# Four graph layers over eight graphs: unrolled, with both feed-forward products in fp16 parts

### What does this kernel compute?

```python
x = _layernorm(x + _L0_gnn_ref(x, adj, ...))          # graph attention, ELU
x = _layernorm(x + _L1_gnn_ref(x, adj, ...))          # the three layers below
x = _layernorm(x + _L2_gnn_ref(x, adj, ...))          # graph attention, ELU
x = _layernorm(x + _L3_gnn_ref(x, ..., adj))          # graph attention, softmax over columns
# in _L1_gnn_ref, for l in range(3):
    attn = softmax(where(mask, leaky(si[:, :, None] + sj[:, None, :] + attn_b[l]), -inf))
    h = layernorm(x + einsum('bij,bjd->bid', attn, x), g1[l], beta1[l])
    ff = gelu(h @ W1[l] + b1[l], approximate=False) @ W2[l] + b2[l]     # 256 -> 1024 -> 256
    x = layernorm(h + ff, g2[l], beta2[l])
```

### What does the change do?

The loop is written out: one timetable spans eight graphs, the last steps of a pair stand in the first slot of the next pair, and nothing is cleared between pairs. W1 and W2 are both split into fp16 parts, in slots 1, 4 and 6 of the first pair instead of the prologue, and are stored for later pairs. In the feed-forward tiles ScalarE computes Gelu twice, in fp32 and in fp16; VectorE subtracts them to get the low part. The second product becomes three fp16 matmuls per 128 nodes, the one with the low part one tile later. Masks of the next pair's second graph are made in slot 10.

```diff
+FFN_RING = 6
+GRAPHS = 8
-SLOTS = [(g, passes) for passes in ROUNDS for g in range(2)]
+PAIR = [(g, passes) for passes in ROUNDS for g in range(2)]
+SLOTS = [(b + g, passes) for b in range(0, GRAPHS, 2) for g, passes in PAIR]
...
+    "weights_first": [
+        ("weight", (0, 1), "D4 A4"),
+        ("weight", (0, 2), "D10 A10"),
+    ],
+    "weights_next": [
+        ("weight", ("{l}", 1), "D1 A1"),
+        ("weight", ("{l}", 2), "D9 A9"),
+    ],
...
-        w2 = sb("w2", [P, KC, D], F32)
+        w2h, w2l = sb("w2h", [P, KC, D], F16), sb("w2l", [P, KC, D], F16)
...
+        ph, pl = sb("ph", [P, FFN_RING, HALF], F16), sb("pl", [P, FFN_RING, HALF], F16)
...
                     def contract(T, n):
-                        s = T % RING
-                        pe.wait_ge(p_made, T + 1)
+                        s = T % FFN_RING
+                        pe.wait_ge(p_made, p_count(T))
                         for c in range(HC):
                             if k == 0:
                                 wait_accumulator(T, half, c)
-                            last = pe.matmul(acc[:, c, 0:D], p32[:, s, c * P:(c + 1) * P], w2[:, k, :],
-                                             start=(k == 0), stop=(k == KC - 1))
+                            for i, wt in enumerate((w2h, w2l)):
+                                pe.matmul(acc[:, c, 0:D], ph[:, s, c * P:(c + 1) * P], wt[:, k, :],
+                                          start=(k == 0 and i == 0), stop=False)
+                        if k >= 1:
+                            contract_low(T - 1, k - 1)
+                        if k == KC - 1:
+                            contract_low(T, k)
+
+                    def contract_low(T, k):
+                        s = T % FFN_RING
+                        pe.wait_ge(pl_made, pl_count(T))
+                        for c in range(HC):
+                            last = pe.matmul(acc[:, c, 0:D], pl[:, s, c * P:(c + 1) * P], w2h[:, k, :],
+                                             start=False, stop=(k == KC - 1))
                         last.then_inc(tile_done, 1)
...
                     # ScalarE, feed-forward tile
                             act.activation(p32[:, s, :], vu[:, T % 2, :], ACT.Gelu, bias=bias, scale=1.0 / WSCALE).then_inc(p_made, 1)
+                            if T >= FFN_RING and PASSES[(T - FFN_RING) // TILES][1] == "ffn":
+                                act.wait_ge(tile_done, T - FFN_RING + 1)
+                            act.activation(ph[:, T % FFN_RING, :], vu[:, T % 2, :], ACT.Gelu, bias=bias, scale=1.0 / WSCALE).then_inc(p_made, 1)
...
                     # VectorE, feed-forward tile
                         if kind == "ffn":
+                            dve.wait_ge(p_made, p_count(T))
+                            if T >= FFN_RING and PASSES[(T - FFN_RING) // TILES][1] == "ffn":
+                                dve.wait_ge(tile_done, T - FFN_RING + 1)
+                            dve.tensor_tensor(pl[:, T % FFN_RING, :], p32[:, T % RING, :], ph[:, T % FFN_RING, :], ALU.subtract).then_inc(pl_made, 1)
                             return
...
-            clear_semaphores()
-
-        emit(False, 0, 0)
-        with nc.Fori(0, B // 2) as pair_no:
-            emit(True, pair_no, (pair_no + 1) % (B // 2) if B > 2 else 0)
+        emit()
```

More of the change, by code:

```diff
@@ L48 @@
     "tr_ps": ("P", {"tr": 2}), "tr_made": ("A", {"tr": 2}), "tr_lo": ("D", {"tr": 2}),
+    "w_hi": ("A", {"weight": 1}), "w_lo": ("D", {"weight": 1}),
     "wh_ps": ("P", {"proj": 1}), "wh_made": ("A", {"proj": 1}),
@@ L397 @@
         ("rr", (5,), "A15 P13"),
+        ("mask>", (0,), "D7.5"),
+        ("mask>", (1,), "D8"),
+        ("mask>", (2,), "D8.5"),
+        ("mask>", (3,), "D9"),
+        ("mask>", (4,), "D9.5"),
+        ("mask>", (5,), "D10"),
+        ("mask>", (6,), "D10.5"),
+        ("mask>", (7,), "D12"),
     ],
@@ L468, in planned @@
     for step, rest, places in PLAN[name]:
-        ahead = step.endswith(">")
-        steps.append(((step.rstrip(">"), NEXT if ahead else g, *(fill(x) for x in rest)),
-                      {p[0]: float(p[1:]) for p in places.split()}))
+        graph = g + 2 if step.endswith(">") else g
+        if graph < GRAPHS:
+            steps.append(((step.rstrip(">"), graph, *(fill(x) for x in rest)), {p[0]: float(p[1:]) for p in places.split()}))
     return steps
@@ L484, in background @@
 def background(k):
-    g = 1 - SLOTS[k][0]
+    pair, k = divmod(k, len(PAIR))
+    g = 2 * pair + 1 - PAIR[k][0]
     if 3 <= k <= 6:
[L488 to L491, removed]
-AHEAD = ("maskT", "tr", "proj", "split", "rows", "t", "s8", "max", "row_term", "mean", "rr")
[L498 to L514, removed]
@@ new lines, in background @@
+        weights = planned("weights_next", g, l=k // 2 - 1) if pair == 0 and k in (4, 6) else []
+        return weights + planned("slots_3_to_6", g, a=(k - 1) // 2 + 1, l=(k - 3) // 2)
+    if k == 0 and pair == 0:
+        return planned("slot_0", g)
+    if k in (0, len(PAIR) - 1):
+        g = g if k else g - 2
+        ahead = [((s[0], g + 2, *s[2:]) if s[0] in AHEAD else s, at_) for s, at_ in planned("slot_11", g)]
+        return [(s, at_) for s, at_ in ahead if s[1] < GRAPHS]
+    steps = planned(f"slot_{k}", g)
@@ new lines, in background, with timetable @@
+    if pair == 0 and k == 1:
+        steps += planned("weights_first", g)
+    return steps
+AHEAD = ("maskT", "tr", "proj", "split", "rows", "t", "s8", "max", "row_term", "mean", "rr")
+def timetable(engine):
+    first = [x for c in range(8) for x in (("mask", 0, c), ("maskT", 0, c))]
+    for half in range(2):
+        first += [("tr", 0, 0, half)] + [("proj", 0, 0, c) for c in range(4 * half, 4 * half + 4)]
+    first += [x for half in range(2) for x in (("split", 0, 0, half), ("rows", 0, 0, half), ("t", 0, 0, half),
+                                               ("s8", 0, 0, half), ("max", 0, 0, half, tuple(range(8))))]
+    first += [("row_term", 0, 0), ("mean", 0, 0), ("rr", 0, 0)]
+    parts = {"mask": "D", "maskT": "PA", "tr": "PA", "proj": "PA", "split": "D", "rows": "PA",
+             "t": "PA", "s8": "PA", "max": "D", "row_term": "D", "mean": "PAD", "rr": "PA"}
+    table, start = [(-1.0, s) for s in first if engine in parts[s[0]]], 0
@@ L517, in timetable @@
         start += TILES * len(passes)
-    table += [(start + at_[engine], s) for s, at_ in planned("tail", 1) if engine in at_]
+    table += [(start + at_[engine], s) for s, at_ in planned("tail", GRAPHS - 1) if engine in at_]
     return sorted(table, key=lambda entry: entry[0])
@@ L565, in build @@
     R = D + 2
-    assert (NC, HC * P, KC, L, B % 2) == (8, HALF, 8, LAYERS, 0)
+    assert (NC, HC * P, KC, L, B) == (8, HALF, 8, LAYERS, GRAPHS)
     ctx = ExitStack()
@@ L595, in pair @@
         def pair(name, shape, dt):
-            return [sb(f"{name}{g}", shape, dt) for g in range(2)]
+            return [sb(f"{name}{g}", shape, dt) for g in range(2)] * (GRAPHS // 2)
         x_cur, x_in = pair("x_cur", [P, NC, D], F32), pair("x_in", [P, NC, R], F32)
@@ L613, in build @@
         yT = sb("yT", [P, DC, N], F32)
-        yTh, yTl = sb("yTh", [P, DC, N], F16), sb("yTl", [P, DC, N], F16)
+        yTh, yTl = (yT[:, k, :].bitcast(F16).rearrange("p (c n) -> p c n", c=DC) for k in range(2))
+        ph, pl = sb("ph", [P, FFN_RING, HALF], F16), sb("pl", [P, FFN_RING, HALF], F16)
         adj_sb = sb("adj_sb", [P, 2, N], I32)
@@ L764, in build @@
[L764 to L777, removed]
+         spr_made, rr_ps, rr_made, v_ps, x_made, p_made, pl_made, tile_done, acc_free, elu_min, elu_exp, var_made, rstd_made,
@@ L778, in at, with emit @@
+         ln_made, hb_made, r3_made, l3_copy, w_in, w_hi, w_lo, w_out, dve_step, stored_0, stored_1) = sems
+        adj_loaded, x_loaded, stored = (adj_loaded_0, adj_loaded_1), (x_loaded_0, x_loaded_1), (stored_0, stored_1)
+        def emit():
+            tables = {e: timetable(e) for e in "DAPG"}
+            counts = {}
+            for name, (engine, signals) in SIGNALS.items():
                 value = 0
@@ L780, in at @@
                     value += signals.get(s[0], 0)
-                    if s == step:
-                        return value
-                raise KeyError(step)
+                    if s[0] in signals:
+                        counts[name, s] = value
+            def at(sem, *step):
+                return counts[sem.name, step]
             def chunk_free(q, c):
@@ L793, in emit, with p_count, pl_count @@
             score_tiles = [T for T in range(ALL_TILES) if PASSES[T // TILES][1] == "att"]
+            score_index = {T: A for A, T in enumerate(score_tiles)}
+            def p_count(T):
+                return sum(1 if PASSES[t // TILES][1] == "att" else 2 for t in range(T + 1))
+            def pl_count(T):
+                return sum(PASSES[t // TILES][1] == "ffn" for t in range(T + 1))
             def moving(g, a):
@@ L799, in run, with halves_of @@
             def run(engine, tile, step):
```

(165 more changed lines are left out.)

14 lines of the change are left out of this document (5 added, 9 removed).

### Where does the old version spend its time?

How to read it: one execution, slowest core, us unless ns; L and a number is a source line. 1 busy time by engine, 2 the same in 40 slices (tenths; PEclk the granted TensorE clock), 3 DMA queues, 4 the chain that set the end, 5 groups by cost and what they waited for, 6 DMA issues and landing times. The chain is left out here.

```text
span 3910.8 us, 47827 instructions
## 1 busy us (share of the span) xinstructions
PE 3422.5 (88%) x16332; PEld 2461.9 (63%) x16520; DVE 2714.3 (69%) x8324; ACT 1368.2 (35%) x2385; POOL 291.2 (7%) x214
## 2 busy tenths in 40 slices
PE   2789999998689999998867999999876899999986
PEld 1466766666466777666645677666654667766665
DVE  2587676786567767778648767678765877667865
ACT  2333333334343333333433333333443333333344
POOL 0001100100000101010000001011000001101000
PEclk9899999999899999999989999999998999999998
DMA  4200000010110000010020000001002000000101
GB/s 158 76 1 1 22 1 33 1 33 9 51 50 1 1 22 14 20 33 1 22 87 1 1 22 1 33 1 33 1 22 87 1 1 22 1 33 1 33 1 33
DMA packets 52866, 94.14 MB, mean 24 GB/s; under 512 B 5984, under 2 KB 38144, under 8 KB 52608
## 3 DMA queue, kind: packets, MB, share of 16 engines
q1 hardware_dynamic: 52608, 90.89, 7.0%
HBM read 79.35 MB, written 11.53 MB: 23 GB/s over the span
## 5 line engine op out<-in xcount | busy, mean ns | idle before, releaser
L1040 PE MATMUL acc<-feat,p 128*128 128x258 f32 x4096 | 1017.6, 395 | 36.8 <-DVE e L1386 20.3
L1040 PEld LDWEIGHTS acc<-feat,p 128*128 128x128 f32 x4096 | 804.5, 198 | 204.8 <-issue 51.7
L1465 DVE SCALAR_TENSOR_TENSOR xt<-s_row,n8t,vu 128x512 f32<-128x512 f32 x768 | 561.3, 746 | 456.1 <-PE vu L1019 227.5
L1181 ACT ACTIVATE p<-xt,st 128x512 f32<-128x512 f32 x640 | 454.2, 723 | 1136.3 <-DVE xt L1465 1126.9
L1090 PE MATMUL acc<-w,p 128*128 128x256 f32 x3072 | 726.6, 379 | 6.8 <-DVE x_cur L1382 5.3
L1090 PEld LDWEIGHTS acc<-w,p 128*128 128x128 f32 x3072 | 582.6, 190 | 117.1 <-issue 9.0
L1293 DVE CUSTOM_DVE_ANT_0 junk<-t_row,mask 128x512 bf16<-128x512 f32 x656 | 412.6, 688 | 184.5 <-ACT t_row L1148 184.0
L1014 PE MATMUL vu<-maskT,ident_big 128*128 128x512 fp8e4 x768 | 301.7, 393 | 185.4 <-DVE xt L1465 108.5
L1202 POOL TENSOR_TENSOR rstd<-vare,neg_half 128x4 f32<-128x4 f32 x160 | 178.5, 1116 | 3504.7 <-DVE vare L1344 3504.7
L1190 ACT ACTIVATE p<-vu,b1c 128x512 f32<-128x512 f32 x384 | 262.6, 684 | 305.7 <-PE vu L1077 304.0
L1063 PE MATMUL acc<-feat,p 128*128 128x256 f32 x1024 | 260.7, 401 | 48.5 <-DVE feat L1404 38.8
(11 more groups left out here) (147 smaller groups left out, 3634.5 us busy)
## 6 DMA issues: line engine op xcount, KB each, us to landing
adj_sb<-in_adj_dram SPq DMA_DIRECT2D x72, 512.0 KB, 4.3
w<-in_L_gnn_W_dram SPq DMA_DIRECT2D x12, 1024.0 KB, 8.2
x_in<-in_x_dram SPq DMA_DIRECT2D x9, 1024.0 KB, 6.0
out_dram<-x_cur SPq DMA_DIRECT2D x16, 512.0 KB, 2.9
w1h<-w_split SPq DMA_DIRECT2D x12, 512.0 KB, 3.3
w1l<-w_split SPq DMA_DIRECT2D x12, 512.0 KB, 4.3
x_cur<-in_L_gnn_W_dram SPq DMA_DIRECT2D x3, 1024.0 KB, 10.2
w_split<-yTh SPq DMA_DIRECT2D x2, 512.0 KB, 2.6
```

Source lines behind the costliest of these rows:

```text
L1040: last = pe.matmul(acc[:, c, 0:R], p32[:, s, c * P:(c + 1) * P], moving(g, a)[:, j, :], start=(j == 0), stop=(j == NC - 1 and a not in (0, ...
L1181: act.activation(p32[:, s, :], xt[:, A % RING, :], ACT.Exp, bias=t_j).then_inc(p_made, 1)
L1465: dve.scalar_tensor_tensor(out=xt[:, A % RING, :], in0=s8_row[g][:, half * HALF:(half + 1) * HALF], scalar=n8t[g][:, j:j + 1], in1=vu[:, T ...
```

### How long did it take before?

| what | value |
|---|---|
| profiled execution, its own time | 3912.43 us |
| its span in the trace | 3910.8 us |
| TensorE busy | 3422.5 us (88%) |
| VectorE busy | 2714.3 us (69%) |
| ScalarE busy | 1368.2 us (35%) |
| granted TensorE clock, mean | 0.963 |
| second product, L1090, 3072 fp32 passes | 726.6 us busy |
| Gelu of a tile, L1190, 384 times | 684 ns each |
| fp16 low part of the features, L1256 on VectorE, 128x512 | 686 ns each |

### Faster or slower?

Change in run time: +3.1%.

The changed kernel takes 4030.06 us, median of four runs (4029.36 to 4032.67), against 3911.36 us of the kernel before: a ratio of 1.0306, 95% interval 1.0288 to 1.0324. It is slower by 119 us; 146 us faster was forecast.

What follows compares the result with a forecast made beforehand. TensorE was taken to pace the feed-forward passes, with VectorE's order eating most of their saving. 3911 us less 50 in the passes and 96 outside gave 3765 us, 8 times in 10 between 3690 and 3835.

Steps and rivals of the forecast that it cites:

- the matmuls: Second product of the feed-forward tiles: twelve fp16 matmuls take 1.3 us against 1.72, 0.42 us less per tile, 161 us over 384.
- everything outside the passes: Boundaries, last round and prologue, outside the feed-forward passes: together 96 us saved.
- TensorE's first aggregation: Prologue, 31 us of matmuls in 95: losing its three weight splits saves about 30 us.
- The gap at each boundary between two pairs: End of a loop round: of about 27 us some 22 go at each of three boundaries, 66 us.
- The last column passes: Last round: its preparation of a next graph goes, saving 15 us.
- Three attention stretches of the first pair: First pair: six weight splits placed there give back 15 us of the gain.
- The last two terms: Last round's dropped preparation of a next graph, 15 us saved; six splits in the first pair, 15 us given back.
- I expect 2 us of the 6.8 to be left per pass.: Feed-forward passes: waits for VectorE leave 2 us of the 6.8 us matmul saving per pass, 50 us in all.
- The two waits that were named: Feed-forward passes: TensorE loses some 2.5 us after tile 16 and some 4 us more after tile 24.
- the wait at the head of the pass: After tile 16: take of attention sums stands behind tile 17's Gelu pair and subtraction, some 2.5 us of TensorE.
- the other wait: After tile 24: maxima, row term and norm (about 10 us) precede tile 27's subtraction, some 4 us more of TensorE.
- The way to slower: VectorE ends last throughout the feed-forward passes, losing 6 us in each of 24: about 3960 us; slower given chance 0.05.

### Why was the prediction wrong?

**The cause.** The kernel became slower because VectorE's new subtraction tied its instruction order to the feed-forward tiles (16 to 31 of a slot; 0 to 15 are the attention pass ahead). Steps on which TensorE depends now stand behind subtractions that wait for the Gelu of later tiles. TensorE's waits in the 24 passes rose from 11.0 to 284.7 us; the largest were for the take of the attention sums (121.9 us, 24 times) and for the norm ahead of the transposes (89.4 us, 24 times). Moving the first subtractions behind the take, the norm ahead of two subtractions and the transposes behind one more tile, with no instruction added or removed, brought 4030.1 us to 3839.4. The subtractions' amount, 271.8 us of VectorE or 11.3 per pass, is the smaller cause: with all three moves in place, cutting them to 8 of 512 columns, which takes some 8 us out of a pass, gained another 89 us (3750.0).

**Right: the matmuls.** The prediction took twelve fp16 matmuls as 1.3 us against 1.72 us for eight fp32 passes. A settled tile after shows 1.31. The first product and these twelve take 2.62 us (2467.55 to 2470.17) against 3.02 us before. With the order mended, a middle-layer pass fell from 52.2 us to between 49.8 and 51.8, and with the subtractions also cut to 8 columns to 47.4.

**Right: everything outside the passes.** Forecast was a gain of 96 us; measured were 109.5. TensorE's first aggregation starts at 95.5 instead of 126.6 us (31; 30 were forecast). The gap at each boundary between two pairs fell from 27.6 us to 0.8, of which the column passes of the first three pairs give back some 4.7 us each, 66 us in all as forecast. The last column passes take 96.0 instead of 126.2 us, now that no next graph is prepared behind them: 30 where 15 were forecast. Three attention stretches of the first pair, where the weight splits now stand, are longer by about 23 us where 15 were forecast. The last two terms missed in opposite directions, so part of the agreement of the sum is luck. Written out, with the second product left in fp32, the kernel took 3792.2 us.

**Wrong: "I expect 2 us of the 6.8 to be left per pass."** The matmuls were to save 6.8 us in each of the 24 passes, and waits for VectorE were to take most of it back. Each pass lost 227/24 = 9.5 us instead. The two waits that were named, 2.5 and 4 us, would by themselves leave 0.3 us and not 2; that slip is worth 41 us of the forecast, and 3808 us would still have been faster than before. What failed is larger: three terms of the sum.

First, the wait at the head of the pass was put at 2.5 us and cost 5.1 (121.9/24). The prediction saw that the take, VectorE's step that empties the accumulators of the attention sums, would stand behind the Gelu pair and the subtraction of tile 17. It did not see that the subtraction of tile 16 also holds back the other graph's dot products and split, placed between tiles 16 and 17. Most of them used to run early, while TensorE finished the attention pass. Now VectorE idles for 4.23 us ahead of that subtraction and does them after it. With the first subtractions moved behind the take, this wait fell to 5.6 us in all 24 passes and the kernel took 3906.9 us.

Second, the other wait was looked for in the wrong place. Some 4 us were expected after tile 24, in a burst of VectorE work. They came after tile 18, where TensorE's transposes wait for the norm (89.4/24 = 3.7 us). In the first two layers that norm stands behind the subtraction of tile 20. The waits for the first tiles of the next attention pass (29.8 us over all passes), for row terms (28.9 us) and for the subtraction itself (13.5 us) are small.

Third, TensorE's clock was left out of the sum. After the change, the mean granted clock of a pass is 0.89 to 0.94 in the first two layers and 0.87 to 0.90 in the last, where the kernel before shows 1.00 in all 24. In one middle-layer pass it is 1.00 when TensorE begins to wait for the take, 0.50 from late in that wait of 4.91 us until some 5 us after the restart, and 1.00 from there on: after the wait the matmuls of 256 columns start 0.21 us apart, and 0.11 us apart once the pass has settled. The Trainium skill, page "TensorE: Matmul & The Clock Gate", Part 1, says that a throttled clock of 1.2 GHz is the default and sustained activity releases it to 2.4. The trace agrees, with 0.50 and 1.00 as the only two levels in its records. The price can be read between two kernels with the same matmuls: outside its waits TensorE needs 1510.1 - 284.7 = 1225 us for the 24 passes after the change, and 1221.9 - 76.0 = 1146 us with the moves made and the subtractions cut. The difference, about 80 us, goes with the lower clock and was not tested by itself. If the clock is its cause, it is most of why the matmuls, 161 us cheaper by the forecast, gave only 47 us in the changed kernel (1225 against 1272 us before); in the other they gave 126 us.

**The way to slower was named, with the wrong weight and in the main the wrong mechanism.** The prediction gave it a chance of 0.05 and imagined a VectorE with too much work, losing 6 us per pass. But VectorE was busy for only 44.07 of 58.60 us in a middle-layer pass (43 us were forecast). With the subtractions cut to 8 columns and every wait kept, it was busy for 35.67 of 55.10 us, the wait for the take was still 92.2 us in all, and the kernel took 3923.3 us: 107 us less, but still no faster than before.

What stays open: with the moves made, fp16 parts still lose to fp32 (3839.4 against 3792.2 us). The passes of the last layer take 57 to 63 us where fp32 takes 53 to 56. Their order was hardly touched, and in all but one of them TensorE still waits 3.6 to 4.5 us at a time for VectorE's work on the first tiles of the next attention pass. Whether a better order there would beat fp32 was not tested.

### What carries over to other kernels?

Before you put a new per-tile instruction on an in-order engine, list the steps behind it that another engine waits for: they now inherit its waits, however idle the engine is. An engine without an instruction in a stage may be running ahead through it, so the places written in its plan are not when it works; read the times in the trace. And when a change lets the pacing engine wait for several microseconds, add the time at the lower clock to the sum.

### What was not expected of the hardware?

- A wait of 4.91 us halved TensorE's matmul rate beyond its own end: the granted clock is 0.50 from 2445.0 to 2451.7 us, of which TensorE was idle for the first 1.9, and matmuls of 256 columns start 0.21 us apart after 2447.07 us and 0.11 us apart in the settled tile at 2468.86. The second wait of the same pass, 3.12 us for the norm, left the granted clock at 1.00.
- The 128x512 subtraction (fp32 and fp16 in, fp16 out) has a median of 687 ns, and single ones took up to 2644 ns. All 12 that took over 0.75 us had started while GpSimd's 128x1024 fp32 addition ran, and each ended 0.55 us after that addition did: the one at 2452.73 us took 1.82 us beside an addition that ran from 2451.65 for 2.35 us. The four that started just ahead of such an addition took 0.69 us, and the addition took 2.45 to 2.77 us. So the two did not run side by side here, whichever came first; no experiment changed it. The Trainium skill, page "VectorE: DVE Perf Modes", section on the TRN2 errata, gives (N+151)/0.96 ns, 691 at 512, for an fp32 addition of two tensors. The median of this subtraction is near it.
